# Triangular solve of a chunked delta rule split into two halves by tiles, the second spread over the recurrence

## The diff under test

- The layout of the solve: the 512 solves lie so that each quarter of the free axis holds 8 whole tiles (tile, head and chunk over the 128 partitions), where before the four chunks of a tile lay in the four quarters. Each group of 4 tiles is gathered with one DMA in place of four.
- Products and sums go over blocks of up to 16 columns, not 8, and over two quarters, not four.
- Ahead of the recurrence only quarters 0 and 1 (tiles 0 to 15) are solved and stored. Quarters 2 and 3 (tiles 16 to 31) are solved by a generator, of which each state update `t_s` issues the next `SPARE` = 2 instructions behind it.
- SyncE's loop over the pairs of tiles is unrolled; at i = 6 it waits for the last row of the second half, stores quarters 2 and 3, and waits for that transfer after the store of an output.
- In the first stage (`project`) GpSimd fills the ones of `gate.v17` ahead of those of `head.KX` and `ones3`.

```diff
--- before.py
+++ after.py
@@ -320,13 +320,12 @@
 
         @block.gpsimd
         def _(pool):
-            nc.gpsimd.memset(eps[:], LN_EPS).then_inc(ready, 1)
+            nc.gpsimd.memset(eps[:], LN_EPS)
+            nc.gpsimd.memset(gate.v17[:, :, :, DH:DH + 1], 1.0).then_inc(pd, 4)
+            pool.wait_ge(pd, 4)
+            nc.gpsimd.memset(head.KX[6 * DH:6 * DH + 3, :], 1.0).then_inc(ready, 1)
             pool.wait_ge(ready, 1)
-            nc.gpsimd.memset(head.KX[6 * DH:6 * DH + 3, :], 1.0).then_inc(ready, 1)
-            pool.wait_ge(ready, 2)
             nc.gpsimd.memset(ones3[:], 1.0).then_inc(ready, 1)
-            pool.wait_ge(ready, 3)
-            nc.gpsimd.memset(gate.v17[:, :, :, DH:DH + 1], 1.0).then_inc(pd, 4)
             for g in range(G):
                 for m in range(4):
                     pool.wait_ge(ad, A(g, f"mid_{m}"))
@@ -452,7 +451,7 @@
             def drift(g):
                 if g == 0:
                     pe.wait_ge(bias_cut, 8)
-                    pe.wait_ge(ready, 3)
+                    pe.wait_ge(ready, 2)
                 pe.wait_ge(hvd, HV(g - 2, "hn"))
                 for j in range(J):
                     dst = hp[:, g % 2, j, :]
@@ -1466,9 +1465,9 @@
             def gather(g):
                 n = J * HB
                 sp.wait_ge(xout[2], (16 * g + 32) * CT)
-                for c in range(CT):
-                    sp.dma_start(AF[n * g:n * g + n, c, :, :].rearrange("n i x -> n (i x)"),
-                                 a_dram[g, :, c, :, :].rearrange("n i x -> n (i x)")).then_inc(gathered, 16)
+                half = n * CT * (g % 2)
+                sp.dma_start(AF[half:half + n * CT, g // 2, :, :].rearrange("n i x -> n (i x)"),
+                             a_dram[g, :, :, :, :].rearrange("n c i x -> (n c) (i x)")).then_inc(gathered, 16)
             for g in range(G):
                 if g + 1 < G:
                     sp.wait_ge(bvd, BV(g, "to_1"))
@@ -1477,7 +1476,7 @@
                     gather(g - 1)
                 store(g)
             gather(G - 1)
-            sp.wait_ge(gathered, 16 * CT * G)
+            sp.wait_ge(gathered, 16 * G)
             for s in xout:
                 sp.wait_ge(s, (16 * G + 16) * (CT if s is xout[2] else 1))
 
@@ -2002,7 +2001,8 @@
     NU = T // U
     LA, LT = 7, 4
     HEAD = 2
-    WB = 8
+    WB = 16
+    SPARE = 2
 
     def column_blocks(i):
 
@@ -2051,7 +2051,8 @@
         wl, gm_done, gm_mm, gm_cp = sem("w5_loaded"), sem("gm_done"), sem("gm_mm"), sem("gm_copied")
         cleared = sem("delta_cleared")
         unit, prod, row = sem("unit_set"), sem("products"), sem("rows_done")
-        head_out, rest_out = sem("tt_head_out"), sem("tt_rest_out")
+        prod1, row1 = sem("later_products"), sem("later_rows_done")
+        head_out, rest_out, later_out = sem("tt_head_out"), sem("tt_rest_out"), sem("tt_later_out")
         loaded = [sem(f"tile_loaded{b}") for b in range(2)]
         t_loaded = [sem(f"tt_loaded{b}") for b in range(2)]
         df, dt_, af, at_, mf, mt_, gi = (sem(n) for n in ("dve_front", "dve_tail", "act_front", "act_tail",
@@ -2068,8 +2069,8 @@
 
         @block.sync
         def _(sp):
-            rows_of = lambda a: a.rearrange("p n c i -> p (n c i)")
-            tt_rows = tt_dram.rearrange("t h c x -> (t h) (c x)")
+            rows_of = lambda a: a.rearrange("p n c i -> p n (c i)")
+            tt_rows = tt_dram.rearrange("t h c x -> (t h c) x").rearrange("(n p) x -> p n x", p=P)
             sp.dma_start(causal[:], d["c_causal"]).then_inc(wl, 16)
             sp.dma_start(id64[:], d["c_id64"]).then_inc(wl, 16)
             sp.dma_start(chunk[:], d["c_chunk"]).then_inc(wl, 16)
@@ -2104,12 +2105,14 @@
             load(1, 1)
 
             sp.wait_ge(row, C - 1)
-            sp.dma_start(tt_rows[0:HEAD * HB, :], rows_of(TT[0:HEAD * HB, :, :, :])).then_inc(head_out, 16)
+            first = HEAD * HB * CT
+            sp.dma_start(tt_rows[0:first, 0:1, :], rows_of(TT[0:first, 0:1, :, :])).then_inc(head_out, 16)
             sp.wait_ge(head_out, 16)
             load_inverse(0, 0)
             load_inverse(1, 1)
-            sp.dma_start(tt_rows[HEAD * HB:, :], rows_of(TT[HEAD * HB:, :, :, :])).then_inc(rest_out, 16)
-            sp.wait_ge(rest_out, 16)
+            sp.dma_start(tt_rows[first:, 0:1, :], rows_of(TT[first:, 0:1, :, :])).then_inc(rest_out, 16)
+            sp.dma_start(tt_rows[:, 1:2, :], rows_of(TT[:, 1:2, :, :])).then_inc(rest_out, 16)
+            sp.wait_ge(rest_out, 32)
 
             def load_pair(i):
                 for b in range(2):
@@ -2127,9 +2130,14 @@
 
             for i in range(3):
                 load_pair(i)
-            with sp.Fori(3, NU - 1) as i:
+            for i in range(3, NU - 1):
                 load_pair(i)
+                if i == NU // 2 - 2:
+                    sp.wait_ge(row1, C - 1)
+                    sp.dma_start(tt_rows[:, 2:4, :], rows_of(TT[:, 2:4, :, :])).then_inc(later_out, 16)
                 send(i - 3)
+                if i == NU // 2 - 2:
+                    sp.wait_ge(later_out, 16)
             for n in range(NU - 4, NU):
                 send(n)
             sp.wait_ge(out_sent, 16 * NU + 16)
@@ -2270,19 +2278,43 @@
                                         chunk[:].rearrange("p (o c q) -> p o c q", o=1, q=1)
                                         .broadcast_to([P, T, CT, 2]), ALU.mult).then_inc(gm_done, 1)
             dve.wait_ge(unit, 3)
+
+            def products(own, i, done):
+                if i >= 2:
+                    dve.wait_ge(row if done is prod else row1, i - 1)
+                for a, b in column_blocks(i):
+                    nc.vector.tensor_tensor(tmp[:, own, a:b, a:i], AF[:, own, i:i + 1, a:i].broadcast_to([P, 2, b - a, i - a]),
+                                            TT[:, own, a:b, a:i], ALU.mult).then_inc(done, 1)
+                    yield
+
+            def sums(own, i, done, rows_done):
+                for n, (a, b) in enumerate(column_blocks(i)):
+                    dve.wait_ge(done, before[i] + n + 1)
+                    last = nc.vector.tensor_reduce(TT[:, own, a:b, i], tmp[:, own, a:b, a:i], AX.X, ALU.add)
+                    if b == i:
+                        last.then_inc(rows_done, 1)
+                    yield
+
             for i in range(1, C):
                 if i == WB:
                     dve.wait_ge(gm_mm, 1)
                     nc.vector.tensor_copy(gall[:], rp[:, 0:T * CT * 2]).then_inc(gm_cp, 1)
-                if i >= 2:
-                    dve.wait_ge(row, i - 1)
-                for a, b in column_blocks(i):
-                    nc.vector.tensor_tensor(tmp[:, :, a:b, a:i], AF[:, :, i:i + 1, a:i].broadcast_to([P, J, b - a, i - a]),
-                                            TT[:, :, a:b, a:i], ALU.mult).then_inc(prod, 1)
-                for n, (a, b) in enumerate(column_blocks(i)):
-                    dve.wait_ge(prod, before[i] + n + 1)
-                    last = nc.vector.tensor_reduce(TT[:, :, a:b, i], tmp[:, :, a:b, a:i], AX.X, ALU.add)
-                last.then_inc(row, 1)
+                for _ in products(slice(0, 2), i, prod):
+                    pass
+                for _ in sums(slice(0, 2), i, prod, row):
+                    pass
+
+            def later_rows():
+                for i in range(1, C):
+                    yield from products(slice(2, 4), i, prod1)
+                    yield from sums(slice(2, 4), i, prod1, row1)
+
+            later = later_rows()
+
+            def solve_on(n):
+                for _ in range(n):
+                    next(later, None)
+
             dve.wait_ge(wl6, 16 * 6)
             nc.vector.tensor_copy(w8b[:], w8[:].bitcast(mybir.dt.int8)).then_inc(wcast, 1)
             nc.vector.tensor_tensor(wo[:], wo[:], k["ga1"][:].rearrange("p (o c) -> p o c", o=1)
@@ -2325,6 +2357,7 @@
                 after = SB[b][:, c + 1, :, :] if c < CT - 1 else SB[1 - b][:, 0, :, :]
                 nc.vector.tensor_tensor(after, BB[b][:, :, c, :],
                                         rp[:, 0:P].rearrange("p (a c) -> p a c", a=2), ALU.add).then_inc(dt_, 1)
+                solve_on(SPARE)
 
             def head_sums(n):
                 dve.wait_ge(a1, A1(n, "sq"))
```

## What the kernel has to compute

```python
A = -(kb @ jnp.swapaxes(k, -1, -2)) * strict_lower
for i in range(1, chunk):                        # the triangular solve, chunk = 32
    A = A.at[..., i, :i].add(jnp.einsum('...j,...jc->...c', A[..., i, :i], A[..., :i, :i]))
T = A + jnp.eye(chunk)
u = T @ v
w = T @ kb
def step(S, xs):                                 # the recurrence over the chunks
    qi, ki, ui, wi, g = xs
    attn = qi @ jnp.swapaxes(ki, -1, -2) * tril_inc
    u_t = ui - wi @ S
    o_i = qi @ S + attn @ u_t
    S_new = g[..., None, None] * S + jnp.einsum('bhck,bhcv->bhkv', ki, u_t)
    return (S_new, o_i)
```

## Where the time went without the edit

| | us |
|---|---|
| median of three runs | 2851.95 |
| lowest and highest | 2844.72, 2855.34 |
| the profiled execution, its own time | 2857.65 |
| its span | 2855.6 |
| busy: TensorE, VectorE, ScalarE, GpSimd | 2571.8, 2252.2, 1632.8, 200.6 |

### One profiled run, no edit

The page is one execution under the profiler, slowest core; times in us unless marked ns, Lnnn a source line. Parts: engine busy times, 40 slices in busy tenths (PEclk is TensorE's granted clock), DMA queues, the critical chain, the costliest instruction groups (busy, mean ns, idle before and its releaser), DMA issues. The chain is left out here.

```text
span 2855.6 us, 86153 instructions
## 1 busy us (share of the span) xinstructions
PE 2571.8 (90%) x36552; PEld 1600.6 (56%) x36552; DVE 2252.2 (79%) x4310; ACT 1632.8 (57%) x2422; POOL 200.6 (7%) x232
## 2 busy tenths in 40 slices
PE   6988999999999999999999989999989998128996
PEld 3444666666655566556666535555536666027774
DVE  4788999989998999999999725655647998766887
ACT  2514777777777777777777771111116777126663
POOL 1372000000000000000000000000000000000000
PEclk8998999999999999999999999999999999559998
DMA  4423101110111101110110011000001333223441
GB/s 154 152 40 78 23 10 28 28 29 5 27 28 29 21 12 28 28 29 5 28 28 7 7 36 35 29 15 29 0 8 49 104 100 105 83 54 95 123 122 59
DMA packets 158670, 133.38 MB, mean 47 GB/s; under 512 B 103103, under 2 KB 136007, under 8 KB 153287
## 3 DMA queue, kind: packets, MB, share of 16 engines
q1 hardware_dynamic: 152583, 124.09, 18.0%
q10 hardware_dynamic: 4224, 4.19, 0.5%
q0 software_dynamic: 1536, 0.40, 0.1%
HBM read 79.99 MB, written 46.66 MB: 44 GB/s over the span
## 5 line engine op out<-in xcount | busy, mean ns | idle before, releaser
L815 DVE TENSOR_REDUCE attn_pm<-attn_MS 128x1 f32<-128x512 f32 (+2 forms) x2160 | 1251.0, 638 | 124.7 <-PE attn_MS L865 107.4
L801 ACT ACTIVATE attn_PT<-attn_ES 128x1024 f32<-128x1024 f32 (+5 forms) x1152 | 1040.8, 951 | 379.4 <-PE attn_ES L917 375.6
L932 PE MATMUL attn_MS<-attn_PT,attn_VH 128*17 128x512 f32 (+2 forms) x4608 | 640.3, 557 | 0.4 <-issue 0.2
L865 PE MATMUL attn_MS<-head_KX,head_QX 96*32 96x512 bf16 (+8 forms) x3264 | 342.9, 359 | 1.8 <-DVE attn_pm L815 1.0
L865 PE MATMUL attn_MS<-after_attention,attn_QX 96*32 96x512 bf16 (+8 forms) x2880 | 317.5, 359 | 2.5 <-issue 1.2
L865 PE MATMUL attn_MS<-attn_KX,attn_QX 96*32 96x512 bf16 (+7 forms) x2880 | 315.8, 364 | 1.5 <-DVE attn_pm L815 1.1
L917 PE MATMUL attn_ES<-head_QX,head_KX 99*32 99x512 bf16 (+6 forms) x3456 | 282.8, 360 | 9.0 <-DMA head_QX<-attn_parts 4.5
L917 PE MATMUL attn_ES<-attn_QX,attn_KX 99*32 99x512 bf16 (+7 forms) x2880 | 241.5, 358 | 5.3 <-DMA attn_QX<-attn_parts 2.9
L917 PE MATMUL attn_ES<-attn_QX,after_attention 99*32 99x512 bf16 (+10 forms) x2880 | 240.1, 357 | 2.5 <-DMA attn_QX<-attn_parts 2.5
L1329 PE MATMUL l0out_ring<-l0out_w,l0out_sT 128*128 128x512 f32 x512 | 225.0, 592 | 0.0
L932 PEld LDWEIGHTS attn_MS<-attn_PT,attn_VH 128*17 128x17 f32 x4608 | 184.6, 98 | 54.9 <-issue 2.3
(11 more groups left out here) (326 smaller groups left out, 3465.9 us busy)
## 6 DMA issues: line engine op xcount, KB each, us to landing
vk_beta<-front_vk SPq DMA_DIRECT2D x8, 1024.0 KB, 4.0
kq_transposed<-l0out_w_in SPq DMA_DIRECT2D x8, 1024.0 KB, 5.4
delta_VK<-vk_beta SPq DMA_DIRECT2D x32, 256.0 KB, 2.9
delta_QK<-kq_transposed SPq DMA_DIRECT2D x32, 256.0 KB, 2.9
attn_QX<-qk_parts SPq DMA_DIRECT2D x60, 128.0 KB, 6.8
after_attention<-attn_out SPq DMA_DIRECT2D x18, 256.0 KB
x_res<-in_L_attn_x_dram ACTq DMA_DIRECT2D x8, 512.0 KB, 7.7
qk_parts<-project_hi SPq DMA_DIRECT2D x8, 512.0 KB, 2.9
```

The lines of the kernel that those rows point to most:

```text
L801: nc.scalar.activation(PT[u % NPT][:, 512 - wa:512 + wb], ES[half][:, 512 - wa:512 + wb], ACT.Exp, scale=DH ** -0.5).then_inc(exp_done, 1)
L815: nc.vector.tensor_reduce(pm[r][:, i, c:c + 1], MS[slot][:, 0:w], AX.X, ALU.max).then_inc(max_taken, 1)
L865: last = nc.tensor.matmul(dst[r, 0:seen], QX[b][0:ROWS, i * P + 32 * g:i * P + 32 * g + 32], KX[b][0:ROWS, 512 * c:512 * c + seen], start= ...
L932: last = nc.tensor.matmul(OP[32 * j:32 * j + DH + 1, 512 - w:512], VH[b][:, kt, :], PT[(2 * n + half) % NPT][:, o:o + w], start=(kt == 0), ...
```

## Forecast, written ahead of the run

VectorE alone was taken to bound the solve, and the recurrence turns from the third on. About 38 us removed less 29 us put back gave 9 us gained: 2843 us, range 2827 to 2857.

## Measured

The edit hardly moved the run time (-0.41%).

| | before | after |
|---|---|---|
| median, us | 2849.86 (16 runs) | 2837.64 (16 runs) |
| lowest and highest | 2842.76, 2855.34 | 2829.88, 2845.49 |
| ratio, 95% interval | | 0.9959 [0.995, 0.9969] |
| the same pair again, on another chip | 2849.6 (23 runs) | 2841.05 (11 runs), 0.9975 [0.9965, 0.9984] |
| span of the profiled execution | 2855.6 | 2832.1 |

The change gains 12 us in one comparison and 7 to 9 in the other. The two profiled executions differ by 23.5 us, so the spans alone can't be used: 9.2 us of that lies ahead of the solve, and the profiled execution of the kernel before (2857.65 us) was itself 8 us over its median.

A forecast was written before the change was run, and what follows sets the result against it.

The forecast's parts named there:

- The first half: Triangular solve ahead of the recurrence: solving only half there, 45 us in place of 73.5, saves about 28.5 us.
- Half the bytes in the transfer ahead of the recurrence: Transfer between solve and recurrence: 1.97 MB shrinks to 0.92 MB, so about 5 of its 10.95 us go.
- The earlier start: Program start: ScalarE waits for the ones in v, no longer behind a 3.51 us memset; 3.6 us less.
- The gather with one issue: Last gather ahead of the solve: four issues (1.70 us) become one, 1.3 us less.
- exposed in the turns: First six recurrence turns: of another 45 us of VectorE work, 28 us lengthen the turns, losses in the packing included.
- the late store: Mid-recurrence transfer of the second half: it may hold one load up, 1 us.
- The way to a slower kernel: Recurrence: inserted work delays state update to next state matmul, TensorE's clock drops; 2872 us, chance of slower 0.12.

## Afterwards

### Why the prediction was right

The forecast was 9 us of gain, 2843 us; measured were 12 us (2837.6, ratio 0.9959 [0.995, 0.9969]) and, on a second chip, about 8 (0.9975). Direction and size hold, but by luck as well: several terms were mis-sized and one did not show, and they nearly cancelled. Forecast were 38 us removed and 29 put back; about 32 and 19 to 21 were found. (A turn is the work on two tiles of the recurrence, from one first state update to the next; turns 0 to 5 take the second half of the solve.)

**Main cause.** Half of the triangular solve no longer stands ahead of the recurrence, and of the VectorE work put into the recurrence instead more than half runs in VectorE's idle time. Measured between the solve's start and the end, as means of two profiled executions of each form (389.9 and 386.6 us with the old solve, 375.6 and 377.2 with the change):

| part | change, us |
|---|---|
| the solve ahead of the recurrence, 73.6 to 47.6 | -25.9 |
| from there to the first state update, 14.9 to 13.3 | -1.6 |
| turn 0, 21.8 and 20.7 to 17.0 and 18.2 | -3.7 |
| turns 1 to 5, 87.1 and 85.8 to 106.1 and 105.4 | +19.3 |
| turn 6 to the end | 0 |
| sum | -11.9 |

With both halves solved ahead, and the rest of the change kept, the kernel took 2867.4 us, 0.6% more than before (1.0058 [1.004, 1.0076]). So the move makes the gain, and it has to win back first what the split costs. With the second half left out it took 2816.5 us: the second half costs 21 us where it stands now, and about 47 where it is not overlapped.

**The first half would save 28.5 us: it saved 25.9.** The step that failed is the cost per instruction. It was taken as 0.106 us, from the group's busy time of 37.3 us for 76 products. That busy time counts time in which two neighbours overlap only once; 76 times the mean of 539 ns is 41.0 us, which leaves 0.154 us per instruction beside 1.04 ns per element. In the new form 46 instructions with a mean of 541 ns give 0.156 us. With blocks of 16 a row has one or two products, then sums that need them, so fewer neighbours are independent and less overlaps: 1.2 us over the 46 products (24.9 of durations, 23.7 of busy time), before 3.7 us over 76. The whole solve in two halves took 95.0 us in place of 73.6. The Trainium skill, "VectorE: DVE Perf Modes", section "The TRN2 errata", states a fixed term of about 150 cycles for an instruction; at the clock of 0.96 GHz that it gives for VectorE, this is 156 ns by my estimate. This case's rows, with 154 and 156 ns, agree.

**Half the bytes in the transfer ahead of the recurrence would give 5 us: 1.6 and 3.7 were found.** The size was right by luck, as the reason failed for most of it. The 1.6 us are the small store of the first two tiles, on which the first loads wait. It moves 128 KB in both kernels, and took 3.70 us from 8 partitions and 1.9 us from 32 in the new layout; it stood in no term. The 3.7 us of turn 0 belong to the large store. In the kernel before, the load of the third tile waited for it 4.8 us longer than for the other thing that it needs, a product of VectorE for the first tile. With all of T stored ahead in the new layout, 1.97 MB again but in three transfers of at most 8 KB per partition and not in one of 16 KB, that was 1.1 us: from the first issue to the release it took 7.1 us, where the one transfer took 10.95. With half of T stored, it was nothing. So 3.7 of the 4.8 us came with the layout, and only 1.1 with half the bytes. Turn 0 took 18.7 us even where all of T was stored ahead.

**The earlier start would give 3.6 us: the times show none of it.** The step that failed is that a wait removed at the start of the program moves the end. Alone in the kernel before, it moved the first transposing matmul from 41.8 to 37.9 us (of this 1.2 us are the fills' own earlier begin) and the time by a ratio of 1.000 [0.9989, 1.001]. The ratio leaves room for 3 us at most. With the old order put back in the changed kernel, the ratio was 0.9957 where it had been 0.9959, with an interval of 5 us to either side. In the profiled execution of the kernel before with the new order, the lead went at the start of the attention, where TensorE worked at a granted clock of 0.50 until about 164 us, against about 156 in the kernel before. The other seven profiled executions, the changed kernel's among them, show no such late rise. So this accounts for one execution, and what keeps the gain out of the medians stays open.

**The gather with one issue would give 1.3 us: 0.9 and 0.2 were found.** From VectorE's last coefficient instruction to the first product it is 12.9 us, before 13.8; in the second pair of executions 13.2 and 13.4. Three issues went, but the single transfer of 64 partitions takes 3.5 us from issue to landing, those of 16 partitions took 2.2 to 2.6.

**28 us would be exposed in the turns, and 1 us at the late store: 19 to 21 and 0 were measured.** The mechanism held: the first two turns hid their share, and from turn 3 on VectorE was the bound. In turn 4 it worked 22.76 of 23.30 us (from and to, length, then the busy us of TensorE, its weight loads, VectorE, ScalarE and GpSimd, the granted clock, the DMA share and GB/s):

```profile
2591.60:2614.90 23.30, 18.31 (x324) 14.49 (x324) 22.76 (x54) 11.09 (x34) 2.26 (x1) 0.85 0.30 85
```

Forecast were 0, 2, 3, 6, 8 and 7 us and 2 us of losses. Against the run without the second half, turns 1 to 5 were longer by 0.7, 1.4, 3.6, 6.8 and 9.3 us. The early turns hid more than I gave them. One reason is that a turn was taken as 16 us, the length of the later ones, while turns 0 to 3 of the kernel before take 21.8, 17.3, 18.4 and 18.8 us and so hold more idle time of VectorE. The last turn lost more than VectorE's work explains: VectorE is busy 22.30 of its 25.60 us, and 2.41 us of the rest is one wait for a state matmul, as its timeline shows (start, duration, and in brackets the idle time before). TensorE, idle for a quarter of that turn, has a granted clock of 0.73 in it, so it ran part of the time at 1.2 GHz and not at 2.4. In another execution that clock was 0.86 and the turn 24.3 us, not 25.6: the difference goes with about a microsecond.

```profile
2638.06 0.29 DVE L2358 TENSOR_TENSOR delta_SB<-delta_BB,delta_rp 128x128 f32<-128x128 f32 x1 [2.41 <-PE delta_rp L2600]
```

The store of the second half cost nothing: its turn and the one behind it took 16.3 us each, as without the second half.

**The way to a slower kernel** was that the inserted work delays the chain from one state update to the next. With four instructions behind each update instead of two, turn 2 took 31.2 us with VectorE busy 30.9, and the kernel took 2833 us, no more than with two. It is the amount of VectorE work that counts, and its grain far less: turn 0 grew by about 3 us. The lower clock was there as well, 0.78 in that turn, but TensorE had idle time to spare.

### What to carry to other kernels

Work moved from a stretch that one engine bounds into a later stage is free only up to that engine's idle time in each turn of the stage: sum both per turn, and expect the engine's full rate beyond (here 26 of 46.7 us were free). Splitting a dependent chain costs instructions and overlap, so price an instruction by count times mean, not by the group's busy time. A wait removed at the start of a long program should be counted as a gain only once it is timed alone, and a pair of single traces can differ by twice the gain (23.5 us in the spans here against 12 in the medians).

### What the runs showed of the hardware

The shape of a store matters at equal bytes. T for the first two tiles, 128 KB, took 3.70 us from 8 partitions in rows of 16 KB, and 1.9 us from 32 partitions in rows of 4 KB. The Trainium skill, "DMA: Bandwidth & Descriptors", section "Why a DMA increments its semaphore by 16 and not by 1", says that a transfer is spread over the largest number of DMA engines, up to 16, that divides the outer sizes, by which these are 8 and 16 engines. The two times are in line with that, though the row length changed with them. For the large store, 120 partitions in one transfer against 96, 128 and 128, it would be 15 against 16 engines, which can't make 10.95 us out of 7.1, and no run separates the row length from the number of transfers.
